# A gated cross-attention and ternary MLP block on 8 cores: the last 128 tokens' output in two pieces, and new orders of work on every engine

**Trace summary.** One profiled execution on the slowest core, in us unless ns is written; L12 is line 12 of the kernel. 1 busy time (PEld: TensorE's weight loads), 2 busy tenths in 40 slices (PEclk: granted clock), 3 DMA queues, 4 the chain that ended last, 5 costly groups with the idle time before them and its releaser, 6 DMA issues.

```text
span 51.6 us, 1349 instructions; the slowest of 8 cores (51.1 to 51.6 us)
## 1 busy us (share of the span) xinstructions
PE 44.7 (87%) x466; PEld 36.7 (71%) x466; DVE 37.7 (73%) x101; ACT 35.0 (68%) x79; POOL 19.1 (37%) x50
## 2 busy tenths in 40 slices
PE   1999658999999886999999969979999999999700
PEld 1997638858876443798888948757978898888500
DVE  3517432999956993899999999999999455929620
ACT  0905250444989999999999723699999999970000
POOL 3758843579529107106500170019000000299200
PEclk9999999999999999999999999999999999999999
DMA  0397989989993000000000000000000000000442
GB/s 0 109 375 87 208 295 308 318 248 323 316 330 114 0 0 6 0 0 13 0 0 6 0 0 0 0 0 13 0 0 0 0 0 0 0 13 0 142 170 95
DMA packets 2023, 4.50 MB, mean 87 GB/s; under 512 B 224, under 2 KB 992, under 8 KB 1760
## 3 DMA queue, kind: packets, MB, share of 16 engines
q1 hardware_dynamic: 1872, 4.33, 27.7%
q10 hardware_dynamic: 144, 0.08, 0.5%
HBM read 3.89 MB, written 0.52 MB: 85 GB/s over the span
## 4 chain that ended last, share of the span: by engine, by line
PE 43%; DVE 30%; DMA 12%; issue 3%; ACT 3%; SPq 2%; DVEq 1%
PE psum L988 14%; PE psum L1007 13%; DMA Wq_s<-Wq 12%; DVE p_lo L595 6%; DVE nm_pair L571 5%; PE psum L812 4%; PE psum L791 4%; PE psum L798 3%; DVE o_s L604 3%; DVE w_int L636 3%; DVE x L611 2%; DVE q_lo L565 1%; DVE rz L602 1%; DVE W_t L642 1%; DVE x2T_lo L616 1%
## 5 line engine op out<-in xcount | busy, mean ns | idle before, releaser
L257 POOL TENSOR_TENSOR rstd<-mean_var,neg_half 128x1 f32<-128x1 f32 x8 | 4.9, 613 | 9.9 <-DVE mean_var L538 9.8
L646 DVE TENSOR_TENSOR h_lo<-h_f,h_hi 128x512 f16<-128x512 f32 x8 | 5.4, 689 | 3.1 <-ACT h_hi L354 3.0
L1007 PE MATMUL psum<-W_t,h_hi 128*128 128x256 f16 x32 | 7.4, 273 | 0.0
L1007 PE MATMUL psum<-W_t,h_lo 128*128 128x256 f16 x32 | 7.4, 272 | 0.0
L447 ACT ACTIVATE h_f<-psum,small_s 128x256 f32<-128x256 f32 x16 | 6.8, 482 | 0.1
L306 POOL TENSOR_TENSOR y<-x,b_g 128x512 f32<-128x512 f32 x2 | 3.2, 1602 | 8.7 <-ACT b_g L437 8.7
L988 PE MATMUL psum<-x2T_lo,W_t 128*128 128x256 f16 x32 | 6.1, 273 | 0.3 <-DVE x2T_lo L616 0.3
L988 PE MATMUL psum<-x2T_hi,W_t 128*128 128x256 f16 x32 | 6.1, 272 | 0.0
L416 ACT ACTIVATE probs<-psum 128x512 f32<-128x512 f32 x10 | 5.5, 609 | 0.0
L354 ACT ACTIVATE h_hi<-h_f 128x512 f16<-128x512 f32 x8 | 5.0, 640 | 0.1
L354 ACT ACTIVATE p_hi<-probs 128x512 f16<-128x512 f32 x8 | 4.9, 642 | 0.0
(11 more groups left out here) (131 smaller groups left out, 114.3 us busy)
## 6 DMA issues: line engine op xcount, KB each, us to landing
W_s<-W SPq DMA_DIRECT2D x2, 1024.0 KB, 10.9
x_s<-x SPq DMA_DIRECT2D x2, 256.0 KB, 4.7
out<-y SPq DMA_DIRECT2D x4, 128.0 KB, 1.8
Wk_s<-Wk SPq DMA_DIRECT2D x1, 256.0 KB, 3.3
Wq_s<-Wq SPq DMA_DIRECT2D x1, 256.0 KB, 6.0
Wv_s<-Wv SPq DMA_DIRECT2D x1, 256.0 KB, 6.7
Wo_s<-Wo SPq DMA_DIRECT2D x1, 256.0 KB, 10.4
small_s<-small SPq DMA_DIRECT2D x1, 133.0 KB, 9.8
```

The lines of the kernel that those rows point to most:

```text
L257: nc.gpsimd.tensor_tensor(rstd[w][c][:, j:j + 1], mean_var[w][c][:, j, 1:2], neg_half[:, j:j + 1], ALU.pow).then_inc(rstd_set[w][c], 1)
L646: nc.vector.tensor_tensor(h_lo[c][:, 2 * i:2 * i + 2, :], h_f[c][:, 2 * i:2 * i + 2, :], h_hi[c][:, 2 * i:2 * i + 2, :], ALU.subtract).the ...
L1007: ins = nc.tensor.matmul(y_bank[c][j][:, 0:D], part[c][:, f, cols], W2_t[:, f, :], start=(f == 0 and part is h_hi), stop=(f == FT - 1 and ...
```

**Timings so far.**

| what | before |
|---|---|
| time, median of 3 runs | 53.44 us (53.24 to 54.93) |
| the profiled execution's own time | 53.29 us |
| its span on the slowest core | 51.6 us |
| PE (TensorE matmul) busy | 44.7 us, 87% |
| DVE (VectorE) busy | 37.7 us, 73% |
| ACT (ScalarE) busy | 35.0 us, 68% |
| POOL (GpSimd) busy | 19.1 us, 37% |
| chain that ended last | PE 43%, DVE 30%, DMA 12% |

**Task.**

```python
x = x + tanh(g_xattn) * attention(layernorm(x), ctx, Wq, Wk, Wv, Wo)   # 16 heads of 16, 77 keys
h = gelu(layernorm(x) @ ternary(W1).T + b1)                            # 256 -> 1024
x = x + tanh(g_ffn) * (h @ ternary(W2).T + b2)                         # 1024 -> 256

def ternary(w):
    scale = max(mean(abs(w)), 1e-8)
    return clip(round(w / scale), -1, 1)
```

**Change tried.** The last subtile's output (c = 1, j = 1) is made in two pieces of 128 columns, the right one in PSUM bank 4. For the last three hidden tiles TensorE computes the left piece first, then the right. VectorE writes each piece by an operation of its own; ScalarE's queue issues the left piece's store, SyncE's the right one's. All five engines' call lists are reordered; the largest part is shown below, the rest are moves by a place or two, and no call is added or dropped but those of the pieces.

```diff
+    PIECES = ((1, 1), (1, 2))
+        y_right = bank[4]
 # SyncE
-                    sp.wait_ge(y_set[c], j + 1)
-                    sp.dma_start(out[c, :, j], y[c][:, j, :]).then_inc(stored[c], 16)
+                    left = D - D // PIECES[c][j]
+                    sp.wait_ge(y_set[c], sum(PIECES[c][:j + 1]))
+                    sp.dma_start(out[c, :, j, left:D], y[c][:, j, left:D]).then_inc(stored[c], 16)
 # GpSimd: lmask, pmask after the second half's inverse deviations; left_keys after them
-            output_base(0)
             output_base(1)
+            output_base(0)
 # ScalarE
+            def store_left():
+                act.wait_ge(y_set[1], SUB)
+                act.dma_start(out[1, :, SUB - 1, 0:D // 2], y[1][:, SUB - 1, 0:D // 2]).then_inc(stored[1], 16)
...
             gate_tanh()
+            exponentials(1, LEFT)
             weight_size(1, W2_s, in_w2, 0)
-            exponentials(1, LEFT)
+            gelu_table()
             weight_size(1, W2_s, in_w2, 1)
             output_T(1, 0)
+            x2_T(0)
             output_T(1, 1)
-            x2_T(0)
-            gelu_table()
             gelu(0, 0)
             gelu(0, 1)
+            hidden_high(0, 0)
             gelu(0, 2)
-            hidden_high(0, 0)
...
+            store_left()
 # VectorE
-                    dve.wait_ge(f2_done[c], j + 1)
-                    nc.vector.scalar_tensor_tensor(y[c][:, j, :], y_bank[c][j][:, 0:D], tg[:, 1:2], y[c][:, j, :],
-                                                   ALU.mult, ALU.add).then_inc(y_set[c], 1)
+                    for n in range(PIECES[c][j]):
+                        b, width = y_bank[c][j] if n == 0 else y_right, D // PIECES[c][j]
+                        part = y[c][:, j, n * width:(n + 1) * width]
+                        dve.wait_ge(f2_done[c], j + n + 1)
+                        nc.vector.scalar_tensor_tensor(part, b[:, 0:width], tg[:, 1:2], part,
+                                                       ALU.mult, ALU.add).then_inc(y_set[c], 1)
...
             head_outputs(1, 0)
+            normalize(1, 0, 0, x2[0], x2n[0])
+            normalize(1, 0, 1, x2[0], x2n[0])
             head_outputs(1, 1)
-            normalize(1, 0, 0, x2[0], x2n[0])
             ternary(0, W1_t, 0)
             ternary(0, W1_t, 1)
-            normalize(1, 0, 1, x2[0], x2n[0])
+            x2_low(0)
             weight_scale(1)
             residual(1, 0)
+            nearest(1, W2_s, 0)
             statistics(1, 1, 0, x2[1], x2_set[1], 1)
-            x2_low(0)
             residual(1, 1)
...
 # TensorE: mlp_out takes pieces=(); a piece is a matmul of 128 columns into its own bank
-            weight_sum(1)
             output_transposes(1, 0)
+            x2_transposes(0)
+            weight_sum(1)
+            project(1, 0)
             output_transposes(1, 1)
-            project(1, 0)
-            x2_transposes(0)
-            project(1, 1)
             mlp_in(0, 0)
             mlp_in(0, 1)
+            project(1, 1)
             mlp_in(0, 2)
...
-            mlp_out(1, 6, [1])
-            mlp_out(1, 7, [1])
+            mlp_out(1, 4, [1])
+            mlp_out(1, 5, [1], [0])
+            mlp_out(1, 6, [1], [0])
+            mlp_out(1, 7, [1], [0])
+            mlp_out(1, 5, [1], [1])
+            mlp_out(1, 6, [1], [1])
+            mlp_out(1, 7, [1], [1])
```

More of the change, by code:

```diff
@@ L216, in _ @@
                 for j in range(SUB):
-                    sp.wait_ge(y_set[c], j + 1)
-                    sp.dma_start(out[c, :, j], y[c][:, j, :]).then_inc(stored[c], 16)
+                    left = D - D // PIECES[c][j]
+                    sp.wait_ge(y_set[c], sum(PIECES[c][:j + 1]))
+                    sp.dma_start(out[c, :, j, left:D], y[c][:, j, left:D]).then_inc(stored[c], 16)
             for c in range(HALVES):
-                sp.wait_ge(stored[c], 16 * SUB)
+                sp.wait_ge(stored[c], 16 * sum(PIECES[c]))
         @block.gpsimd
@@ L320, in _ @@
             chain(nc.gpsimd.memset(KL_lo[:, :, LH:], 0.0))
+            inverse_deviation(0, 0, 0)
+            inverse_deviation(0, 0, 1)
+            left_keys_for_maxima()
             chain(nc.gpsimd.memset(zeros[:, :], 0.0))
             assert done[0] == N_CONST["sel"], done
-            inverse_deviation(0, 0, 0)
+            inverse_deviation(0, 1, 0)
+            inverse_deviation(0, 1, 1)
             band(lmask[:, :].rearrange("p (s a) -> p s a", s=2), [[-P // 2, 2], [-NL, HQ]], [[P // 2, 2], [NL, HQ]], NL)
-            inverse_deviation(0, 0, 1)
             band(pmask[:, :], [[-KP, 2]], [[KP, 2]], KP)
             assert done[0] == N_CONST["masks"], done
-            left_keys_for_maxima()
             left_keys(KL_hi, kT_hi, kT_hi_set, kl_hi_set)
-            inverse_deviation(0, 1, 0)
-            inverse_deviation(0, 1, 1)
-            left_keys(KL_lo, kT_lo, kT_lo_set, kl_lo_set)
             values(0)
+            pair_keys_low()
             pool.wait_ge(pool_chain, done[0])
@@ L338, in _ @@
             assert done[0] == N_CONST["V"], done
-            pair_keys_low()
+            left_keys(KL_lo, kT_lo, kT_lo_set, kl_lo_set)
+            values_high_low()
             values(1)
-            values_high_low()
             probs_low(0, 0)
@@ L347, in _ @@
             inverse_deviation(1, 1, 1)
+            output_base(1)
             output_base(0)
-            output_base(1)
         @block.scalar
@@ L456, in _ @@
             first_tokens_T(0)
+            first_tokens_T(1)
             keys_T()
-            first_tokens_T(1)
             first_queries_high(0)
+            selectors_copy()
             first_queries_high(1)
@@ L462, in _ @@
             second_tokens_T()
-            selectors_copy()
+            values_copy(1)
             weight_size(0, W1_s, in_w1, 0)
-            values_copy(1)
             second_queries_high()
@@ L481, in _ @@
             probs_high(1, 0)
+            exponentials(1, 2)
             probs_high(1, 1)
-            exponentials(1, 2)
             exponentials(1, 3)
@@ L486, in _ @@
             output_T(0, 0)
+            output_T(0, 1)
             probs_high(1, 3)
-            output_T(0, 1)
             gate_tanh()
+            exponentials(1, LEFT)
             weight_size(1, W2_s, in_w2, 0)
-            exponentials(1, LEFT)
+            gelu_table()
             weight_size(1, W2_s, in_w2, 1)
             output_T(1, 0)
+            x2_T(0)
             output_T(1, 1)
-            x2_T(0)
-            gelu_table()
             gelu(0, 0)
             gelu(0, 1)
+            hidden_high(0, 0)
             gelu(0, 2)
-            hidden_high(0, 0)
             gelu(0, 3)
@@ L503, in _ @@
             gelu(0, 5)
+            hidden_high(0, 1)
+            hidden_high(0, 2)
             x2_T(1)
-            hidden_high(0, 1)
             gelu(0, 6)
             gelu(0, 7)
-            hidden_high(0, 2)
+            hidden_high(0, 3)
             gelu(1, 0)
@@ L512, in _ @@
             gelu(1, 2)
+            gated_bias()
             gelu(1, 3)
@@ L516, in _ @@
             gelu(1, 5)
-            hidden_high(0, 3)
+            gelu(1, 6)
             hidden_high(1, 2)
-            gated_bias()
-            gelu(1, 6)
             gelu(1, 7)
             hidden_high(1, 3)
+            store_left()
         @block.vector
@@ L651, in outputs @@
                 for j in range(SUB):
-                    dve.wait_ge(f2_done[c], j + 1)
-                    nc.vector.scalar_tensor_tensor(y[c][:, j, :], y_bank[c][j][:, 0:D], tg[:, 1:2], y[c][:, j, :],
-                                                   ALU.mult, ALU.add).then_inc(y_set[c], 1)
+                    for n in range(PIECES[c][j]):
[4 more added lines that the diff above has]
+                                                       ALU.mult, ALU.add).then_inc(y_set[c], 1)
             nc.vector.memset(warm[:, :], 0.0).then_inc(warm_set, 1)
             nc.vector.memset(ones[:, :], 1.0).then_inc(ones_set, 1)
-            nc.vector.memset(ones_h[:, :], 1.0).then_inc(ones_set, 1)
             for w in range(2):
@@ L661, in _ @@
                     empty_group(w, c)
-            for c in range(HALVES):
-                nc.vector.memset(nm[c][:, :, :, :], 0.0).then_inc(nm_zero, 1)
             statistics(0, 0, 0, x_s[0], in_x[0], 16)
@@ L669, in _ @@
             normalize(0, 0, 1, x_s[0], xn[0])
+            nc.vector.memset(ones_h[:, :], 1.0).then_inc(ones_set, 1)
+            for c in range(HALVES):
+                nc.vector.memset(nm[c][:, :, :, :], 0.0).then_inc(nm_zero, 1)
             keys_low()
             statistics(0, 1, 0, x_s[1], in_x[1], 16)
[L672 to L675, removed]
             pair_keys_high(0)
             pair_keys_high(1)
+            variance(0, 1, 0)
+            first_queries_low(0)
+            statistics(0, 1, 1, x_s[1], in_x[1], 16)
             pair_keys_high(2)
+            variance(0, 1, 1)
             pair_keys_high(3)
+            first_queries_low(1)
             normalize(0, 1, 0, x_s[1], xn[1])
```

(72 more changed lines are left out.)

**After the run.** Faster: a run takes 0.54% less time than it did.

| what | before | after |
|---|---|---|
| time, median of 22 runs each | 54.85 us (53.06 to 55.20) | 54.47 us (52.87 to 57.71) |
| ratio after to before | | 0.9946, 95% interval 0.9927 to 0.9965 |
| the profiled execution's own time | 53.29 us | 52.94 us |
| its span on the slowest core | 51.6 us | 51.2 us |
| PE / DVE / ACT busy | 44.7 / 37.7 / 35.0 us | 45.1 / 38.2 / 36.0 us |

Both medians contain executions, about half of before's and more than half of after's, in which one core or more ran longer than the rest, and the ratio leaves those out; so it, and not the medians, says what the change did: 0.54% less, about 0.29 us of 53.3.

What follows compares the result with a forecast made beforehand. VectorE was taken to bound the kernel until x2T_lo is written, then TensorE. Gains of 0.25 (TensorE's end), 0.15 (last output operation) and 0.05 (store) sum to 0.45 us, from 53.34 to 52.9 us, range 52.4 to 53.6.

Steps and rivals of the forecast that it cites:

- The level: Whole kernel: starting from 53.34 us, midway between the two lower times before, the forecast was 52.9 us, 52.4 to 53.6.
- The sum, 0.45 us: Whole kernel: 0.25 us at TensorE's end, 0.15 at the last output operation and 0.05 at the last store.
- the store's 0.05 us: Last store, 64 KB instead of 128 KB: 0.1 us gained at most, 0.05 in the sum.
- hardly stops until 48.31 us: TensorE from 34.10 us: a 256-column matmul every 0.109 us; its end moves by only 0.25 us, to about 48.05.
- The projection falls behind x2T_lo: Second half's last tokens: four fp32 matmuls fall behind the first MLP products, so TensorE can't use all of x2T_lo's gain.
- up to 1.3 us: VectorE: weight-scale, residual and statistics steps now run behind x2T_lo, bringing it forward by up to 1.3 us.
- A stall of some tenths: Ahead of h_lo: residual and statistics return as VectorE work, stalling by some tenths, so TensorE's end moves only 0.25 us.
- The work is otherwise the same, whatever its order.: TensorE up to its end: apart from the stall, its work is unchanged by order; its end moves by 0.25 us.
- The pieces as a term of their own: Last output operation: a 128-column piece halves its 0.44 us at best, an estimated gain of 0.15 us.
- The Gelu table: ScalarE: the 1.28 us table load leaves its place ahead of the first Gelu.
- The rival, two further loads for the magnitude passes: Before the projections: two further 1.28 us loads push the MLP back, to 54.8 us; slower by over 2%: chance 0.06.
- Nothing from the orders before 30 us: Before 30 us: the same Wq transfer and VectorE reductions bind, so the orders there give nothing.

**Why the prediction was right in direction, too high in size, and wrong in its level.**

The main cause of the measured outcome: the new orders bring the MLP's input x2T_lo forward, but most of what that gives goes to work that now stands behind it. All distances here are measured from the start of the second half's q_lo (the low part of its queries), an event behind the input transfers, as medians of eight cores. x2T_lo starts 1.13 us earlier (17.51 to 16.38 us), TensorE's last matmul ends only 0.22 us earlier (32.89 to 32.67). From x2T_lo to TensorE's end it now takes 0.91 us more, and 0.86 us of that are the four fp32 matmuls of the projection of the second half's last tokens, which moved behind the first MLP products. The last output operation gains a further 0.17 us, and ends 0.39 us earlier in all. With all new orders but the output in one piece the gain was 0.28 us; so the orders give 0.28 and the pieces 0.11. The time fell by 0.54% (ratio 0.9946, interval 0.9927 to 0.9965), 0.29 us, with 0.19 to 0.39 inside the interval.

Point by point:

- **The level, the step that failed.** The forecast started from 53.34 us, midway between the two lower times before (53.24 and 53.44) of three, and came to 52.9 us with a range of 52.4 to 53.6. Over 22 runs each, the medians were 54.85 us before and 54.47 after, 0.87 above the range. The third time of before, 54.93, was passed over, and 12 of before's 22 times turned out to be 54.82 us or more. So the starting point was 1.5 us too low for a median. The eight lowest times after, 52.87 to 53.12 us, do lie where the forecast put all of them. What makes the higher times wasn't looked into.
- **The sum, 0.45 us.** Too high: from 53.34 us it is a ratio of 0.992, outside the interval. The terms were 0.25 at TensorE's end, 0.15 at the last output operation, 0.05 at the store. The trace has 0.22 and 0.17, together 0.39 us, which is the upper end of what the times allow. The stretch behind the last output operation was 0.1 us shorter, but no run ties that to the smaller store: with all the new orders and a last store of 128 KB it was as short (2.22 us against 2.21, 2.31 before). That leaves the store's 0.05 us not shown. Why the times fell by 0.29 us, and not by 0.39, wasn't tested.
- **TensorE "hardly stops until 48.31 us", taken as its end.** A misreading. At 48.31 us before, TensorE had finished the last subtile but one; its last matmul ended at 48.73. VectorE's last two output operations ran back to back from 48.41 to 49.29, the second starting 0.08 us behind TensorE's end. That the forecast of a shift of 0.25 us came out near is no support for this reading.
- **The projection falls behind x2T_lo, and x2T_lo comes "up to 1.3 us" earlier.** Right: 1.13 us, and 0.91 of it given back.
- **"A stall of some tenths" ahead of h_lo.** Right as a danger, wrong for this kernel. With only the middle reordered (x2T_lo, the table load, the projections and the transposes moved, all else as before), TensorE stood still for 0.64 us, and the end came 0.82 us later than before. The change's other moves take the stall away: its chain shows 0.09 us of idle time there. With three of them added (the first pass over W2 in the place where VectorE would wait for the projection, its ternary step ahead of the normalisations, two more MLP tiles ahead of the transposes) 0.66 us came back; the later orders had to bring 0.44 more.
- **"The work is otherwise the same, whatever its order."** Wrong as a mechanism. The forecast took TensorE's own work for the only limit to its end. With four of its late matmuls (0.44 us) left out of the changed kernel, the end moved by no more than 0.01 us: the chain from the last first product through Gelu, h_hi and h_lo is as long. TensorE is also full in that kernel, with 0.02 us of idle time at the hand-over to the last h_lo. So by the trace both limits lie together; shortening the ScalarE and VectorE chain alone wasn't tried.
- **The pieces as a term of their own.** Wrong as a sum of independent terms, and the 0.15 us came out near by luck. In the old orders the pieces cost 0.15 us, as three output operations ran back to back from 48.48 to 49.48 us. In the new ones they gained 0.11: there VectorE had waited 0.32 us for TensorE ahead of its last operation, as the subtile before was finished early.
- **The Gelu table.** The forecast named its 1.28 us but gave it no term. Put back before the first Gelu, with all else as in the change, the load made the end 0.65 us later. The rival, two further loads for the magnitude passes, did not occur: at 29.98 us the pass starts right behind the Gelu table, with no load between. The Trainium skill, "ScalarE: Activation LUTs", section "Table sets: the hidden batching unit", says that cheap functions, abs among them, are in every set; by that rule this rival had no ground, and the trace agrees. The Trainium skill, "ScalarE: Activation LUTs", section "What ACT_TABLE_LOAD costs", gives 1283 ns and 1380 ns more for a drain. The trace has the 1.28 us, but no drain: the operation before ends at 28.57, the load runs from 28.58 to 29.86, the next operation starts at 29.88; the measurement decides.
- **Nothing from the orders before 30 us.** The traces agree as far as q_lo: the median of its start over the eight cores is 15.5 us in both. And the start of x2T_lo is the same with the middle alone as with all orders, 16.38 and 16.39. No run changed the early orders alone.

**What to carry to other kernels.**

When an operation on the path is brought forward, add up what moves behind it on every engine: here 0.86 us of TensorE's work took most of the 1.13 us that x2T_lo had gained, and without companion moves the same step made the end 0.82 us later. Before splitting a last output, look whether the engine that drains it has idle time ahead of it: here the split gained 0.11 us where VectorE had 0.32 us of it, and lost 0.15 us where it had none. Centre a forecast on the quantity that will be measured: three times with one 1.5 us above the others say that the median of many may lie there. Where cores start with a scatter larger than the effect, measure from an event behind the input transfers: stage lengths repeated to 0.01 or 0.02 us on nearly all cores when the ratios of few runs had intervals of 1%.

**What the runs showed of the hardware.**

- An output operation of 128 columns takes 0.35 us and one of 256 columns 0.48: halving the columns saves a quarter.
- fp16 matmuls of half the width follow each other at half the distance: 0.055 us for 128 columns, 0.109 for 256. With the last output in two pieces and no other change, TensorE's last matmul ended 0.04 us later (32.93 us after q_lo against 32.89).
- 64 KB stores landed in 1.6 to 1.9 us, 128 KB ones in 1.7 to 2.1. Where the last store had 128 KB and the new orders, it landed in 1.7 to 1.8 us, the 64 KB one of the changed kernel in 1.6 to 1.8: the size hardly matters. The Trainium skill, "DMA: Bandwidth & Descriptors", section "Anatomy of one DMA", has a fixed part of about 2.0 us for DMAs that GpSimd issues; these, from SyncE and ScalarE, took about that long in all.
